# Expert sums of a routed block: where duplicate tokens are added, and in which format

### What is the reference?

```python
topk_w, topk_idx = jax.lax.top_k(scores, 6)
...
gx = xp[buf_tok]                                  # (64 experts, 64 slots, 256)
gu = jnp.einsum('ech,ehi->eci', gx, gate_up_proj)
g, u = jnp.split(gu, 2, axis=-1)
hid = jax.nn.silu(g) * u
eo = jnp.einsum('eci,eih->ech', hid, down_proj) * buf_w[..., None]
routed = jnp.zeros((T + 1, h)).at[buf_tok.reshape(-1)].add(eo.reshape(-1, h))[:T]
```

### What does the change do?

In the kernel before, a token's rows of a group are summed into the first pair of the group that holds it, and the four sums of a group are finished together by its last pair. Now they are summed into the last pair that holds it, so the sum of pair j takes pairs 0 to j and is finished with pair j. Each sum is copied out and scattered by itself. The output rows are kept as a high and a low half in f16 (ScalarE writes the high one, VectorE the difference), the matrices of equal tokens are f16, and each f32 product becomes two f16 products. `combine` runs one step later. 20 gathered tiles are on chip instead of 12; behind each group's scatters two gathers are issued instead of four.

```diff
-GX = 12
+GX = 20
...
-    c[:, C_LOW] = -2.0 * NT * (p < 64)
+    c[:, C_LOW] = -2.0 * NT * (p >= 64)
...
-        SUM = [bank[5 + i // 2][:, 256 * (i % 2):256 * (i % 2) + 256] for i in range(GROUP)]
+        SUM = [bank[5 + i][:, 0:H] for i in range(2)]
...
             def combine(k):
                 q, j = k // GROUP, k % GROUP
                 pe.wait_ge(sem("same"), k + 1)
-                pe.wait_ge(sem("e_o"), k + 1)
+                pe.wait_ge(sem("e_lo"), k + 1)
+                need(pe, sem("sum_read"), k - 1)
                 for i in range(j + 1):
-                    if i == j and i % 2 == 0:
-                        need(pe, sem(f"sum_read{i // 2}"), 2 * q)
-                    mm = pe.matmul(SUM[i], same[q % 2][j][:, 128 * i:128 * i + 128], e_o[k % 4],
-                                   start=i == j and i % 2 == 0, stop=j == GROUP - 1, skip_group_check=True)
+                    pick, slot = same[q % 2][i][:, 128 * (j - i):128 * (j - i) + 128], (k - j + i) % (2 * GROUP)
+                    pe.matmul(SUM[k % 2], pick, e_hi[slot], start=i == 0, stop=False)
+                    mm = pe.matmul(SUM[k % 2], pick, e_lo[slot], start=False, stop=i == j)
                 mm.then_inc(sem("combined"), 1)
...
-            expert_steps((tokens, 0), (gather_t, 0), (combine, 4), (hidden_t, 2), (gate_up, 1), (down, 3))
+            expert_steps((tokens, 0), (gather_t, 0), (hidden_t, 2), (combine, 5), (gate_up, 1), (down, 3))
...
-            def output_copy(k):
+            def output_high(k):
                 act.wait_ge(sem("e_down"), k + 1)
-                need(act, sem("combined"), k - 3)
-                act.copy(e_o[k % 4], EO).then_inc(sem("e_o"), 1)
+                need(act, sem("combined"), GROUP * (k // GROUP - 1))
+                act.copy(e_hi[k % (2 * GROUP)], EO).then_inc(sem("e_hi"), 1)
             def sum_copy(k):
-                if k % GROUP < GROUP - 1:
-                    return
-                q = k // GROUP
                 act.wait_ge(sem("combined"), k + 1)
-                need(act, sem("added"), 16 * GROUP * (q - 1))
-                for i in range(2):
-                    act.copy(o_s[GROUP * (q % 2) + i], SUM[i]).then_inc(sem("sum_read0"), 1)
-            expert_steps((gathered_copy, 0), (hidden_copy, 2), (sum_copy, 4), (gate_tanh, 1), (output_copy, 3))
+                need(act, sem("added"), 16 * GROUP * (k // GROUP - 1))
+                act.copy(o_s[k % (2 * GROUP)], SUM[k % 2]).then_inc(sem("sum_read"), 1)
+            expert_steps((output_high, 4), (gathered_copy, 0), (hidden_copy, 2), (sum_copy, 5), (gate_tanh, 1))
...
             def scatter(k):
                 pool.wait_ge(sem("idx_s"), k + 1)
-                i = k % GROUP
-                pool.wait_ge(sem(f"sum_read{i // 2}"), 2 * (k // GROUP) + i % 2 + 1)
+                pool.wait_ge(sem("sum_read"), k + 1)
                 need(pool, sem("added"), 16 * GROUP * (k // GROUP))
...
-                for k in range(GROUP * q + GX, min(GROUP * q + GX + GROUP, PAIRS)):
+                for k in range(GX + 2 * q, min(GX + 2 * q + 2, PAIRS)):
                     gather(k)
...
-                need(dve, sem("combined"), k - 2 * GROUP + 1)
+                need(dve, sem("combined"), GROUP * (q - 1))
                 eq = same[q % 2][j]
-                dve.tensor_scalar(eq, TOK[:, 0:128 * j + 128], slot_f[:, k:k + 1], None, ALU.is_equal).then_inc(sem("same"), 1)
+                dve.tensor_scalar(eq, TOK[:, 128 * j:512], slot_f[:, k:k + 1], None, ALU.is_equal).then_inc(sem("same"), 1)
                 dve.wait_ge(sem("same"), k + 1)
-                chain(dve.tensor_reduce(seen[:, k:k + 1], eq[:, 0:128 * j + 64], AX, ALU.add))
+                chain(dve.tensor_reduce(seen[:, k:k + 1], eq[:, 64:], AX, ALU.add))
...
-            def sum_copy(k):
...
-                for i in range(2, GROUP):
-                    dve.tensor_copy(o_s[GROUP * (q % 2) + i], SUM[i]).then_inc(sem("sum_read1"), 1)
-            expert_steps((equal_slots, 0), (sum_copy, 4), (hidden, 1))
+            def output_low(k):
+                dve.wait_ge(sem("e_hi"), k + 1)
+                dve.tensor_tensor(e_lo[k % (2 * GROUP)], EO, e_hi[k % (2 * GROUP)], ALU.subtract).then_inc(sem("e_lo"), 1)
+            expert_steps((output_low, 4), (equal_slots, 0), (hidden, 1))
```

More of the change, by code:

```diff
@@ L250, in block_kernel, with cut @@
             w_dn.append(x_all[0:I2, 5 * i + 3:5 * i + 5, :])
-        def cut(tensor, *widths):
+        def cut(tensor, *widths, dt=F32):
             ap = tensor[:]
@@ L257, in cut @@
                 ap = ap.rearrange(f"p {' '.join(names)} -> p ({' '.join(names)})")
-            ap = ap.bitcast(F32)
+            ap = ap.bitcast(dt)
             ends = [sum(widths[:i + 1]) for i in range(len(widths))]
@@ L263, in block_kernel @@
         g_x = [piece for t in (*q_st, *k_st) for piece in cut(t, *3 * [ROW])]
+        g_x += [piece for t in row for piece in cut(t, ROW, ROW)] + [cut(t, ROW)[0] for t in (hi_hot, lo_hot, tok_hot, k_sq)]
         g_xt = [piece.rearrange("p (c s) -> p c s", c=2) for piece in cut(q_hl[0], H, H)]
@@ L268, in block_kernel @@
         e_th = cut(q_sq, I2, I2)
[L269 to L272, removed]
+        e_hi = [piece for t in v_w for piece in cut(t, *4 * [H], dt=F16)]
+        e_lo = [piece for t in v_w for piece in cut(t, *8 * [H], dt=F16)[4:]]
+        o_s = cut(o_t, *4 * [H]) + cut(o_n, H, H) + cut(o_nt, H, H)
+        same = [cut(a_sq, 512, 384, 256, 128, 512, 384, 256, 128, dt=F16)[GROUP * i:GROUP * i + GROUP] for i in range(2)]
         x_d = x.rearrange("b (t p) h -> b p t h", p=P)
@@ L673, in down @@
                 pe.wait_ge(sem("e_ht"), k + 1)
-                need(pe, sem("e_o"), k)
+                need(pe, sem("e_lo"), k)
                 for e in range(2):
```

### What did one profiled run look like?

The page is one execution under the profiler, slowest core; times in us unless marked ns, Lnnn a source line. Parts: engine busy times, 40 slices in busy tenths (PEclk is TensorE's granted clock), DMA queues, the critical chain, the costliest instruction groups (busy, mean ns, idle before and its releaser), DMA issues.

```text
span 516.5 us, 13434 instructions
## 1 busy us (share of the span) xinstructions
PE 436.7 (85%) x4704; PEld 300.1 (58%) x4704; DVE 353.6 (68%) x1138; ACT 281.1 (54%) x689; POOL 209.0 (40%) x267
## 2 busy tenths in 40 slices
PE   1666989999999999999999999977646999999970
PEld 0443666776766767667767667654433666666640
DVE  4645467878888878888888887766744566666620
ACT  1255566866857867768568578662212344444430
POOL 2025333442433324334424433431007167777544
PEclk9988899999999999999999999998755899999995
DMA  6424428446335245164263663913424689954422
GB/s 198 144 85 143 126 86 255 131 130 208 97 116 162 100 154 162 60 195 123 86 200 95 196 211 124 298 53 109 139 92 117 192 217 276 261 124 82 66 34 32
DMA packets 76789, 73.31 MB, mean 142 GB/s; under 512 B 6110, under 2 KB 68424, under 8 KB 76744
## 3 DMA queue, kind: packets, MB, share of 16 engines
q1 hardware_dynamic: 70600, 64.22, 39.6%
q0 software_dynamic: 6144, 8.51, 9.0%
HBM read 47.26 MB, written 26.38 MB: 143 GB/s over the span
## 4 chain that ended last, share of the span: by engine, by line
PE 62%; ACT 11%; DVE 9%; issue 7%; POOL 5%; DMA 3%; SPq 1%; POOLq 0%; DVEq 0%; ACTq 0%
PE bank L688 8%; PE bank L428 6%; PE bank L473 5%; PE bank L663 5%; ACT a_sq L712 5%; PE bank L460 5%; PE bank L430 5%; PE bank L429 5%; PE bank L485 4%; PE bank L676 3%; PE bank L547 3%; PE bank L563 3%; POOL rs L883 2%; ACT tok_hot L770 2%; PE bank L445 2%
## 5 line engine op out<-in xcount | busy, mean ns | idle before, releaser
L870 POOL TENSOR_SCALAR_AFFINE_SELECT a_sq<-a_sq 128x512 f32<-128x512 f32 x128 | 81.5, 648 | 180.6 <-ACT a_sq L712 178.2
L712 ACT ACTIVATE a_sq<-bank 128x384 f32<-128x384 f32 x256 | 107.5, 510 | 15.9 <-PE bank L446 15.5
L688 PE MATMUL bank<-v_w,a_sq 128*128 128x256 f32 x160 | 42.1, 394 | 6.3 <-ACT v_w L814 6.3
L428 PE MATMUL bank<-x_hi,w_hi 128*128 128x256 f16 x128 | 37.6, 293 | 5.2 <-DVE x_lo L986 2.8
L460 PE MATMUL bank<-a_sq,v_w 128*32 128x256 f32 x512 | 40.9, 391 | 0.4 <-POOL a_sq L870 0.4
L753 ACT CAST x_hi<-bank 128x512 f16<-128x512 f32 x16 | 9.4, 586 | 52.5 <-PE bank L473 52.5
L429 PE MATMUL bank<-x_hi,w_lo 128*128 128x256 f16 x128 | 37.4, 292 | 0.0
L430 PE MATMUL bank<-x_lo,w_hi 128*128 128x256 f16 x128 | 37.2, 291 | 0.0
L688 PEld LDWEIGHTS bank<-v_w,a_sq 128*128 128x128 f32 x160 | 28.0, 191 | 14.8 <-issue 12.4
L925 POOL DMA_INDIRECT out_x<-v_w,idx_s x16 | 25.1, 1571 | 23.7 <-ACT v_w L824 19.5
L547 PE MATMUL bank<-wo_s,o_nt 128*128 128x256 f32 x128 | 33.2, 404 | 1.2 <-ACT o_nt L743 1.2
(11 more groups left out here) (196 smaller groups left out, 1282.6 us busy)
## 6 DMA issues: line engine op xcount, KB each, us to landing
k_stack_d<-k_hl SPq DMA_DIRECT2D x32, 256.0 KB, 2.5
q_st<-q_stack_d SPq DMA_DIRECT2D x32, 256.0 KB, 3.2
k_st<-k_stack_d SPq DMA_DIRECT2D x16, 512.0 KB, 4.5
w_gu<-in_wgu SPq DMA_DIRECT2D x16, 384.0 KB, 4.5
rows_d<-row SPq DMA_DIRECT2D x16, 320.0 KB, 3.0
x_all<-in_wgu SPq DMA_DIRECT2D x12, 384.0 KB, 3.9
x_all<-in_x SPq DMA_DIRECT2D x16, 256.0 KB, 4.8
q_stack_d<-q_hl SPq DMA_DIRECT2D x16, 256.0 KB, 2.1
```

The lines of the kernel that those rows point to most:

```text
L428: pe.matmul(o, w[0], xx[0], start=first, stop=False)
L688: mm = pe.matmul(SUM[i], same[q % 2][j][:, 128 * i:128 * i + 128], e_o[k % 4], start=i == j and i % 2 == 0, stop=j == GROUP - 1, skip_grou ...
L712: sq = act.activation(a_sq[:, h % 8, :], S_BANK[h % 4][:, 0:384], ACT.Square)
L870: m = pool.affine_select(out=a, in_=a, pattern=[[0, 2], [0, 2], [1, P]], compare_op=ALU.is_ge, fill=0.0, base=0, channel_multiplier=-1)
```

### What were the times without the change?

| What | Before |
|---|---|
| Time, median of 3 runs (us) | 519.54 (517.68 to 520.93) |
| Profiled execution: time / span (us) | 518.2 / 516.5 |
| TensorE matmul busy over the span | 436.7 us, 85% |
| VectorE / ScalarE / GpSimd busy over the span | 353.6 / 281.1 / 209.0 us |
| Stretch 470 to 490 us: TensorE / VectorE / ScalarE / GpSimd busy | 19.03 / 13.43 / 8.03 / 13.70 us of 20 |
| Stretch 430 to 450 us: share of DMA engines busy | 1.00 |
| Median from issue to landing, scatters from `v_w` / from `o_t` | 4.5 / 3.7 us |

### Did it help?

Run time went down by 1.3%.

The kernel after takes 512.65 us (median of 4 runs, 512.28 to 513.65); the kernel before, run beside it, 520.23 us. The ratio is 0.9869, with a 95% interval of 0.983 to 0.9908: faster by 1.3% on that ratio, or 7.6 us between the two medians, where some 20 us were forecast.

What follows compares the result with a forecast made beforehand. TensorE bounds the kernel before, GpSimd the one after: gathers to 412 us, scatters to 487, 4 us of waits and a 5.6 us last landing end the span near 497 us. Predicted 500 us, range 493 to 509.

Steps and rivals of the forecast that it cites:

- 4 us in all: GpSimd's total wait between groups for scatters to land: little while gathers stand between, 2 to 3 us at the last.
- two paths of which the longer one counts: Expert stage: GpSimd sets the pace, its span ending near 497 us; TensorE's own path ends close by.
- TensorE could reach about 10.5 us a group: Expert stage on TensorE: cheaper products and the later `combine` shorten a group of four pairs from 12.90 us.
- `combine` one step later: On TensorE: running it later hides the wait for the output copy, perhaps 0.1 us a pair.
- The series of scatters: GpSimd from 412 us: six groups with two gathers at 9.9 us each, two of scatters alone 15 us, to 487 us.
- its way to slower: Scatters under full DMA land 3 us later than gathers cover in eight groups: about 524 us; chance of slower 0.02.
- the prices of the pieces: TensorE product costs: one f32 product 0.44 us, one f16 product of as many columns 0.113 us, two 0.23.
- the forecast's 2.1 us a group: TensorE's saving from replacing ten f32 products a group by pairs of f16 products.
- nearly as full as TensorE: GpSimd in the kernel before: four scatters and four gathers make 12.4 us a group, against TensorE's 12.90.

### Why was the prediction wrong?

The direction was right, the size was not: forecast were 20 us off (500 us, range 493 to 509), measured 7.6 (512.65 us against 520.23, ratio 0.9869, 0.983 to 0.9908).

**The main cause: two limits that hide each other.** The forecast gave TensorE a group of four pairs in 10.5 us, and GpSimd 4 us in all of waiting for scatters to land. Both failed, and each failure alone was enough to hold the kernel within 2 us of where it was. Putting the stages of TensorE back in their old order alone gave 511.47 us; taking away most of the waits for landings alone (every second group added into a scratch tensor, so that half of the sums are missing from the output) 512.47; both together 501.67, inside the range that was forecast. So the two are worth 11.0 of the 12.65 us by which the forecast missed, and only together. The other 1.7 us were not divided further; that kernel still took 10.80 us a group and stood 2.19 us for one late gather. With the order alone put back, TensorE ran ahead and then stood 4.01 and 3.44 us for gathers that GpSimd issues behind late scatters; with the landings alone taken away, the scatters waited for late sums. The forecast took GpSimd and TensorE as two paths of which the longer one counts. They are one: sums release scatters, scatters precede gathers in GpSimd's order, and gathers release TensorE.

**The first step that failed: "TensorE could reach about 10.5 us a group".** It took 12.40 us, against 12.90 before. The diff does not only put `combine` one step later, which the forecast read as a gain; it also puts the transpose of the hidden values ahead of it. That transpose waits for gate and up through tanh and three VectorE instructions, 2.12 us from the start of gate and up. Before, up to 1.97 us of products filled that time; after, TensorE has only `down` and two transposes for it, and stands: 16.6 us in 24 waits, against 1.4 us in 2 before. With these two stages put back in order and nothing else changed, those waits fell to 6.6 us and a group took 10.80 us, so that 1.6 of the 2.1 us which a group would have gained went into the order. With the same exchange made in the kernel before, a group went from 12.90 to 14.14 us and the kernel from 521.25 to 529.66 us. The forecast had added up TensorE's work and not followed what the reordered stage waits for.

**The second: "4 us in all" for landings on GpSimd.** The forecast set a landing at about 4 us from the issue, against 4.4 us that the last scatter of a group and two gathers take, so that the gathers would cover it. From the start of a group's last scatter to the next group's first are 7.44, 7.50 and 6.25 us at the first three boundaries, while the weights of the last 16 pairs are being loaded, and 4.60 to 4.77 us at the next three, where the loads are over. Without those loads (and with the stages in their old order) they are 4.71, 4.68 and 4.62 us, with waits of 0.54, 0.51 and 0.46 us. The series of scatters was to run from 412 to 487 us, plus 4 us of waiting; it ran from 413.44 to 504.77. Of the 12 us more, some seven are landings: GpSimd idles 3.27, 3.34 and 2.08 us at the first three boundaries and 3.08 at the last, 10.6 us beyond the 0.30 that stand between any two of its issues, where 4 were counted. The rest are waits for sums that come at TensorE's pace, 1.51 and 2.07 us among them. The forecast had named this danger, 3 us a group, as its way to slower; it came in three groups of eight.

**Right: the prices of the pieces.** The forecast took an f16 product of 256 columns at 0.113 us from a line of the kernel before; after the change each moves TensorE on by 0.11 us, against 0.44 us for an f32 product. The kernel's TensorE busy time fell from 436.7 to 420.2 us, 16.5 us, which is the forecast's 2.1 us a group in eight groups. The first scatter was forecast at 412 us and came at 413.44, in a stage that began 1.15 us later; the way from the last scatter's end to the end of the span was put at 5.6 us and took 510.3 - 504.8 = 5.5 us.

**What the parts of the change are worth.** With the stages in their old order, f16 products took 511.47 us and f32 products 515.95. Six of ten products left out of the kernel before, a larger saving on TensorE than that of the change, gave 0.9857 of its time, no more than the change. That GpSimd was nearly as full as TensorE, which the forecast said, is borne out: there TensorE stood up to 2.83 us for gathers, and a group took 12.7 us in the mean. Whether 20 tiles gain against 12 isn't settled: with the stages in their old order they took 511.47 and 509.13 us, and the intervals overlap.

**What would be faster.** The stages in their old order, with 16 gathers ahead and the rest behind the first five groups, takes 508.22 us, 0.9744 (0.9713 to 0.9775) of the kernel before. Its limit is GpSimd, which has 32 scatters at 1.86 us, the gathers and the uncovered landings in series: TensorE ends at 487.9 us, the span at 507.2. The wait for a landing can't simply be left out: the Trainium skill (DMA: Bandwidth & Descriptors, Rules for kernel authors) says that an accumulating DMA reads its destination and writes it later, so that another's write in between is lost; no run here shows a lost addend, since none left the wait out on the same tensor.

### What carries over to other kernels?

When a diff makes a stage cheaper and reorders it as well, look at what the old order had hidden: work that stands between a producer and its consumer in one engine's program covers the way through the other engines (here 2.12 us), and cheaper work covers less of it. When two engines feed each other, removing one limit may show next to nothing (here 0.2 and 1.2 us, against 11 for both), so test both edits together before judging either. When a wait keeps its length and its place but the profile names a different releaser each time, look for a cause that all of them share, and test it: the name is only that of the last event.

### What was not expected of the hardware?

From the start of a scatter that adds to the first scatter that had to wait for its landing are 4.65 to 4.69 us, at a busy share of the DMA engines of 0.39 (460 to 500 us of the kernel with the stages back in order and the last gathers early). While weights are loaded it was 7.9 us (434.45 to 442.31 us, two gathers in between, with the stages back in order alone) and once 9.4 us (430.69 to 440.10 us, four gathers in between, with 16 gathers ahead). The median from issue to landing that the profile gives for the kernel after, 3.7 to 4.6 us, hides that.

Halving the bytes of the 0/1 matrices did nothing for VectorE: the sum over 448 columns takes 620 ns in f16 as it did in f32, and the comparison over 512 columns 751 ns against 750. The Trainium skill (VectorE: DVE Perf Modes, The perf-mode tier table) lists `tensor_reduce` at 1x alone, for bf16 as for fp32 data; the trace agrees, with 620 ns for f16 and for f32.
